# Each attention layer of a graph network in one pass instead of three stages

## The diff under test

The three stages of a layer become one, `build_gat`. GpSimd gathers unit u into one of 24 row buffers (a ring, part of it in the memory of `m_src`, which is kept in HBM meanwhile). Eight units are a block of 32 chunks. Once a block's logits are there, its softmax is run in eight parts, one per slot, with a running maximum handed from block to block and the tile's accumulated sums rescaled where a node goes on. Sixteen slots after its gather a unit is weighted in place (on VectorE, before on GpSimd) and summed. The one-hot matrices are built twice, in bf16, the second widened to f32 by ScalarE; a_r is kept as three bf16 parts. `gathered`, `logits` and `exps` in HBM are dropped. Below are added and kept lines only.

```diff
+B = 32
+BU = B // U
+NB = C // B
+RU = 3 * BU
+LAG = 2 * BU
+CH = RU // BU
+UNITS = C // U
...
+def slots(eng, slot, last):
+    for g in range(RU):
+        slot(Turn(eng, 0), g)
+    with eng.Fori(1, WHOLE) as i:
+        turn = Turn(eng, i)
+        for g in range(RU):
+            slot(turn, g)
+    for s in range(WHOLE * RU, UNITS + last):
+        slot(Turn(eng, 0), s)
...
+def build_gat_flags(nc, T, X):
+    with ExitStack() as ctx:
+        S = Sems(nc, ctx, "gfl")
+        flags_in, counted = S("flags_in"), S("counted")
+        with nc.Block() as block:
+            @block.sync
+            def _(sp):
+                with nc.allow_non_contiguous_dma(reason="the first of the next chunk, once"):
+                    for h in range(HEADS):
+                        for w, a in ((P, 0), (1, P)):
+                            rows = X.reset_dst[a:a + Q].rearrange("(b c e) -> c b e", c=B, e=P)[:, :, 0:w]
+                            sp.dma_start(T.flags[h * B:(h + 1) * B, :, a:a + w], rows).then_inc(flags_in, 16)
+            @block.vector
+            def _(dve):
+                dve.wait_ge(flags_in, 16 * 2 * HEADS)
+                link = chain(dve, counted)
+                for k, any_cut in enumerate((T.any_reset, T.any_end)):
+                    link(nc.vector.tensor_reduce(any_cut[:, :], T.flags[:, :, k:P + k], AX.X, ALU.min))
+                    link(nc.vector.tensor_scalar(any_cut[:, :], any_cut[:, :], 0.0, None, ALU.is_lt))
+                nc.vector.tensor_scalar(T.goes_on[:, :], T.flags[:, :, 0], 0.0, None, ALU.is_ge).then_inc(counted, 1)
+                nc.vector.tensor_copy(T.iota_w[:, :, :], spread(T.iota1_f[:, :], U)).then_inc(counted, 1)
+                nc.vector.tensor_copy(T.key_dst[:, :], T.m_dst[:, :, 2]).then_inc(counted, 1)
+                dve.wait_ge(counted, 7)
...
+def build_gat(nc, T, X, name):
...
+        spare = T.m_src[:, :, :].rearrange("p c f -> p (c f)")
+        size = U * ROW
+        rows = [spare[:, k * size:(k + 1) * size].rearrange("p (a c) -> p a c", c=HID + 1) if (k + 1) * size <= C * 4
+                else sb(f"rows{k}", [P, U * HEADS, HID + 1]) for k in range(RU)]
...
+        ps_t = [pb(f"ps_t{k}", (P, 2 * U * P), BF16) for k in range(2)]
+        ps_a = pb("ps_a")
+        ps = [pb(f"ps{h}") for h in range(2)]
+        ps_z = pb("ps_z")
+        ps_m, ps_e = pb("ps_m"), pb("ps_e")
+        ps_row, ps_col, ps_out, ps_ex = ps_m[0:1, 0:2 * P], ps_m[:, 2 * P:2 * P + 2], ps_e[:, P:P + HEADS], ps_e[:, 0:P]
...
+                def slot(i, g):
+                    if (u := unit_of(i, g, 0)) is None:
+                        return
+                    pool.wait_ge(idx_ready, u + 1)
+                    wait_again(pool, summed, u - (RU - 1))
                     pool.sem_inc(pool_step, 1)
                     for j in range(U):
+                        pool.indirect_dma_start(rows[g % RU][:, j * HEADS:(j + 1) * HEADS, :].rearrange("p h c -> p (h c)"),
+                                                None, X.hrow[:, :],
+                                                bass.IndirectOffsetOnAxis(ap=idx[g % 4][:, j:j + 1], axis=0))\
+                            .then_inc(T.moves.sems[g % 4][j], 16)
+                slots(pool, slot, 0)
...
+                def keys(u):
+                    return T.key_dst[:, bass.ds(u * U, U)].unsqueeze(1).broadcast_to([P, P, U])
 
                 def make_hot(i, g):
+                    if (u := unit_of(i, g, 0)) is None:
+                        return
+                    wait_again(dve, hot_turned, u - 1)
+                    nc.vector.tensor_tensor(hot[g % 2][:, :, :], T.iota_w[:, :, :], keys(u), ALU.is_equal)\
+                        .then_inc(hot_ready, 1)
+                def make_z(i, g):
+                    if (u := unit_of(i, g, 0)) is None:
+                        return
+                    b = g // BU
+                    dve.wait_ge(ar_read, u + 1)
+                    wait_again(dve, z_ready, u)
+                    nc.vector.tensor_reduce(ar_e[:, :].rearrange("p (u h) -> p u h", h=HEADS),
+                                            ps_a[:, 0:U * 3 * HEADS]
+                                            .rearrange("p (u k h) -> p u h k", k=3, h=HEADS), AX.X, ALU.add)\
+                        .then_inc(ar_summed, 1)
+                    dve.wait_ge(ar_summed, u + 1)
+                    T.moves.wait(dve, i.i * (RU // 4) + g // 4, g % 4)
+                    if g % BU == 0:
+                        wait_again(dve, pe_at, (block_of(i, g, 0) - CH) * NPE + 1)
+                    nc.vector.tensor_tensor(z[b % CH][:, :, (g % BU) * U:(g % BU + 1) * U].rearrange("p h u -> p u h"),
+                                            rows[g % RU][:, :, HID].rearrange("p (u h) -> p u h", h=HEADS),
+                                            ar_e[:, :].rearrange("p (u h) -> p u h", h=HEADS), ALU.add)\
+                        .then_inc(z_ready, 1)
...
+                def link_block(i, g):
+                    b = block_of(i, g, -BU)
+                    if b is None:
+                        return
+                    zb = z[(g // BU - 1) % CH]
+                    at = [b * NCHAIN + first_of[g % BU]]
+                    def step(ins, settle=True):
+                        at[0] = at[0] + 1
+                        ins.then_inc(chain_at, 1)
+                        if settle:
+                            dve.wait_ge(chain_at, at[0])
+                    def pe(k):
+                        dve.wait_ge(pe_at, b * NPE + k)
+                    resets = T.flags[:, bass.ds(b, 1), 0:P].squeeze(1)
+                    back = slice(None, None, -1)
+                    part = g % BU
+                    if part == 0:
+                        dve.wait_ge(z_ready, b * BU + BU)
+                        step(nc.vector.scalar_tensor_tensor(out=zb[:, :, :], in0=zb[:, :, :], scalar=0.2, in1=zb[:, :, :],
+                                                            op0=ALU.mult, op1=ALU.max))
+                        step(nc.vector.tensor_tensor(zb[:, :, :], zb[:, :, :], repeat(T.m_dst[:, bass.ds(b * B, B), 1], HEADS),
+                                                     ALU.mult), False)
+                    elif part == 1:
+                        pe(1)
+                        step(nc.vector.tensor_tensor_scan(one[:, :], resets, ps_z[:, 0:P], LOW, ALU.add, ALU.max), False)
+                    elif part == 2:
+                        pe(2)
+                        step(nc.vector.tensor_copy(tops[0][:, :, 1:B + 1], ps_row[:, 0:P].rearrange("o (h c) -> o h c", h=HEADS)))
+                        step(nc.vector.tensor_scalar(cuts[0][:, :, 1:B + 1], ps_row[:, P:2 * P].rearrange("o (h c) -> o h c", h=HEADS),
+                                                     NEG, None, ALU.mult))
+                        step(nc.vector.tensor_tensor_scan(runs[0][:, :, :].rearrange("o h c -> o (h c)"),
+                                                          cuts[0][:, :, :].rearrange("o h c -> o (h c)"),
+                                                          tops[0][:, :, :].rearrange("o h c -> o (h c)"), LOW, ALU.add, ALU.max))
+                        step(nc.vector.tensor_copy(handed[0][:, :, :], runs[0][:, :, 0:B]), False)
+                        step(nc.vector.tensor_copy(tops[0][:, :, 0:1], runs[0][:, :, B:B + 1]))
...
+                        step(nc.vector.tensor_tensor(one[:, :], ps_z[:, 0:P], two[:, :], ALU.subtract), False)
+                    elif part == 6:
+                        pe(6)
+                        firsts = ps_row.rearrange("o (k h c) -> o k h c", k=2, h=HEADS)
+                        step(nc.vector.tensor_tensor(drop[:, :], runs[0][:, :, 0], firsts[:, 0, :, 0], ALU.subtract))
+                        step(nc.vector.tensor_tensor(drop[:, :], drop[:, :], firsts[:, 1, :, 0], ALU.mult), False)
+                        step(nc.vector.tensor_scalar(node[:, :], T.iota1_f[0:1, :], T.m_dst[0:1, bass.ds(b * B, 1), 2], None,
+                                                     ALU.is_equal), False)
...
+                def make_again(i, g):
+                    if (u := unit_of(i, g, 1 - LAG)) is None:
+                        return
+                    wait_again(dve, widened, u - 1)
+                    nc.vector.tensor_tensor(again[(g + 1) % 2][:, :, :], T.iota_w[:, :, :], keys(u), ALU.is_equal)\
+                        .then_inc(wide_ready, 1)
+                def rescale(i, g):
+                    if (b := block_of(i, g, -1 - LAG)) is None:
+                        return
+                    tile = tile_at(DVE_T, b * B, 1)
+                    dve.wait_ge(pe_at, b * NPE + 8)
+                    wait_again(dve, added, b * B)
+                    acc = T.acc[:, bass.ds(tile[0] * ROW, ROW)].rearrange("p (h c) -> p h c", h=HEADS)
+                    nc.vector.scalar_tensor_tensor(out=acc, in0=spread(ps_out, HID + 1), scalar=1.0, in1=acc, op0=ALU.add,
+                                                   op1=ALU.mult).then_inc(scaled, 1)
```

(139 more changed lines are left out.)

388 lines of the change are left out of this document (131 added, 257 removed).

## What the kernel has to compute

```python
h = (x @ W).reshape(n, HEADS, HID)
a_l = jnp.einsum('nhc,hc->nh', h, att_l)
a_r = jnp.einsum('nhc,hc->nh', h, att_r)
e = jax.nn.leaky_relu(a_l[src] + a_r[dst], SLOPE) * ew[:, None]
m = jax.ops.segment_max(e, dst, num_segments=n)
m = jnp.where(jnp.isfinite(m), m, 0.0)
ex = jnp.exp(e - m[dst])
s = jax.ops.segment_sum(ex, dst, num_segments=n)
alpha = ex / (s[dst] + 1e-16)
out = jax.ops.segment_sum(h[src] * alpha[:, :, None], dst, num_segments=n)
return out.reshape(n, HEADS * HID) + b
```

## Baseline

| | before |
|---|---|
| time, median of 3 runs | 20304.47 us (20296.23 to 20314.64) |
| span of the profiled execution | 20284.3 us |
| busy share PE, DVE, ACT, POOL | 67%, 56%, 16%, 60% |
| first attention layer: logits, softmax, sums | 2181, 176, 1081 us |
| second attention layer: logits, softmax, sums | 2185, 175, 1075 us |
| DMA share and GB/s in logits, softmax, sums (second layer) | 0.41 and 103, 0.34 and 100, 0.37 and 104 |

### Its profile

The page is one execution under the profiler, slowest core; times in us unless marked ns, Lnnn a source line. Parts: engine busy times, 40 slices in busy tenths (PEclk is TensorE's granted clock), DMA queues, the critical chain, the costliest instruction groups (busy, mean ns, idle before and its releaser), DMA issues. The chain is left out here.

```text
span 20284.3 us, 329820 instructions
## 1 busy us (share of the span) xinstructions
PE 13667.3 (67%) x66511; PEld 10706.7 (53%) x66512; DVE 11400.1 (56%) x33739; ACT 3217.4 (16%) x8768; POOL 12107.4 (60%) x12294
## 2 busy tenths in 40 slices
PE   5777777775666675555466555546379999976666
PEld 2455555554555554444465444435357777743334
DVE  7877778886666632221676222167765555544445
ACT  0111111111111111111001111100034444400000
POOL 0377777776777717777244777724245555347773
PEclk9755555555777755555666555567689999855555
DMA  6133350004333323334333333433223333322223
GB/s 246 51 101 102 101 63 2 2 2 30 79 77 77 74 73 105 104 104 99 103 106 91 105 105 105 100 103 106 77 73 81 81 81 81 60 59 52 52 52 50
DMA packets 1589457, 1629.49 MB, mean 80 GB/s; under 512 B 547407, under 2 KB 1202966, under 8 KB 1574601
## 3 DMA queue, kind: packets, MB, share of 16 engines
q1 hardware_dynamic: 1141067, 946.89, 16.2%
q0 software_dynamic: 366272, 661.64, 15.2%
q10 hardware_dynamic: 82016, 19.87, 0.9%
HBM read 1109.38 MB, written 524.42 MB: 81 GB/s over the span
## 5 line engine op out<-in xcount | busy, mean ns | idle before, releaser
L1265 POOL DMA_INDIRECT ml_rows<-s_h2row,ml_idx x1664 | 1579.5, 949 | 1514.5 <-DVE ml_idx L1284 1116.5
L512 POOL DMA_INDIRECT s_rec_src<-pls_rec,pls_slot x1563 | 1577.6, 1009 | 1237.7 <-ACT pls_rec L524 761.5
L915 POOL DMA_INDIRECT gal_rows<-s_hrow,gal_idx x1664 | 1644.3, 988 | 900.2 <-DVE gal_idx L934 459.0
L1462 POOL DMA_INDIRECT gc_rows<-s_h3row,gc_idx x1664 | 1577.4, 948 | 896.3 <-issue 467.6
L915 POOL DMA_INDIRECT gbl_rows<-s_hrow,gbl_idx x1664 | 1642.5, 987 | 645.6 <-issue 415.1
L778 POOL DMA_INDIRECT mx_rows<-s_xpad,mx_idx x1664 | 1617.0, 972 | 607.0 <-issue 441.9
L512 POOL DMA_INDIRECT s_rec_dst<-pld_rec,pld_slot x1563 | 1564.1, 1001 | 496.7 <-issue 366.4
L1508 PE MATMUL gc_ps<-gc_rows,gc_hot 128*128 128x128 f32 x3328 | 1269.6, 497 | 858.7 <-DMA gc_rows<-s_h3row,gc_idx 456.3
L1508 PEld LDWEIGHTS gc_ps<-gc_rows,gc_hot 128*128 128x128 f32 x3328 | 831.4, 312 | 1296.9 <-DMA gc_rows<-s_h3row,gc_idx 881.3
L622 PE MATMUL pls_ps_at<-pls_table,pls_lo_hot_t 128*128 128x98 f32 x3126 | 1039.4, 449 | 451.6 <-ACT pls_table L530 450.9
L622 PE MATMUL pld_ps_at<-pld_table,pld_lo_hot_t 128*128 128x98 f32 x3126 | 1031.0, 446 | 455.1 <-ACT pld_table L530 454.0
(11 more groups left out here) (384 smaller groups left out, 34537.3 us busy)
## 6 DMA issues: line engine op xcount, KB each, us to landing
s_rec_src<-hist_zeros SPq DMA_DIRECT2D x104, 1056.0 KB, 25.0
s_gathered<-gal_rows SPq DMA_DIRECT2D x416, 264.0 KB, 2.7
gas_rows<-s_gathered SPq DMA_DIRECT2D x416, 264.0 KB, 2.7
s_gathered<-gbl_rows SPq DMA_DIRECT2D x416, 264.0 KB, 2.7
gbs_rows<-s_gathered SPq DMA_DIRECT2D x416, 264.0 KB, 2.7
ml_attr<-s_rec_src SPq DMA_DIRECT2D x416, 256.0 KB, 2.8
pls_rec<-in_edge_attr_dram SPq DMA_DIRECT2D x390, 256.0 KB
mx_reset<-s_reset_src SPq DMA_DIRECT2D x416, 128.0 KB, 3.0
```

The source lines that it names most:

```text
L512: pool.indirect_dma_start(target[:, :], bass.IndirectOffsetOnAxis(ap=slot[g][:, j:j + 1], axis=0), rec[g][:, j, :], None).then_inc(T.moves ...
L915: pool.indirect_dma_start(rows[g][:, j, :, :].rearrange("p h c -> p (h c)"), None, X.hrow[:, :], bass.IndirectOffsetOnAxis(ap=idx[g][:, j: ...
L1265: pool.indirect_dma_start(rows[g][:, j, :], None, X.h2row[:, :], bass.IndirectOffsetOnAxis(ap=idx[g][:, j:j + 1], axis=0))\
L1462: pool.indirect_dma_start(rows[g][:, j, :], None, X.h3row[:, :], bass.IndirectOffsetOnAxis(ap=idx[g][:, j:j + 1], axis=0))\
```

## A guess before measuring

VectorE and TensorE waiting on each other were to set the pace: 4.0 + 3.1 = 7.1 us a unit, two layers 6.1 ms, plus 40 us for flags: 0.73 ms less, 19580 us, 8 in 10 between 18850 and 20250.

## On the chip

Change in run time: -2.5%.

The kernel takes 19801.04 us (median of 4 runs, 19799.19 to 19808.43) against 20301.69 us before (4 runs): a ratio of 0.9754, with a 95% interval of 0.974 to 0.9768.

A forecast was written before the change was run, and what follows sets the result against it.

The forecast's parts named there:

- The removed work: In both attention layers, 6.87 ms together before: the gathered rows' store and reload and the middle stage are dropped.
- the floor of a perfect overlap: In the attention layers: sums wholly hidden under gathers would leave 5.25 us a unit, which was not expected.
- The ring: In each layer: TensorE sums after VectorE's adds and weighting, then reads what VectorE awaits; 7.1 us a unit.
- VectorE's term: VectorE's part of the 7.1 us a unit in the merged layers, taken as 4.0 us.
- the block chain: On VectorE in the merged layers: some 22 small operations a block, about 0.9 us a unit.
- TensorE's term: TensorE's part of the 7.1 us a unit: 3.1 us, from eight passes 1.7, bf16 work 0.8, handoffs 0.6.
- All that stands around the passes: On TensorE in each unit, beside the eight matmul passes: about 0.8 us of bf16 work and 0.6 of handoffs.
- the first and last slots: At each layer's head and tail: cheap slots, with which a layer takes about 3.05 ms.
- What is paid before the layers: Ahead of the attention layers: 40 us allowed for loading the flags, nothing else.
- The way to slower: Register arithmetic and settled waits stretch a unit past 8.1 us; at 8.5 the kernel takes 20700 us; slower 0.11.

## Afterwards

### Why the prediction was right, and where it missed

**The main cause of the outcome** is that gathers and sums now run at the same time, at a pace set by a ring of waits between VectorE and TensorE. A layer is 416 units, each of four chunks of 128 edges. The two attention layers took 8.26 us a unit in three stages (5.25 for gathers and logits, 0.42 for the softmax, 2.58 for the sums) and take 7.33 us in the steady part of the second layer and 7.43 in that of the first: 642 us less with the node stage between them, of which 145 us were spent again before the layers. It isn't the halved DMA traffic: with seven eighths of the store and reload of the gathered rows cut out of the three-stage kernel the time stayed (ratio 0.9995, 0.9985 to 1.0005), and with all of it put back into the one-pass kernel the time rose by only 130 us. The change also makes the one-hot builds cheaper (two of 0.42 us a unit, where the stages had one of 0.70 and two of 0.53); no run puts the old ones back, so their part in the gain is not shown.

**The removed work.** The prediction took the two layers at 6.87 ms before and 5.25 us a unit as the floor of a perfect overlap. The second came out a little lower: with TensorE's order changed so that it reads a_r, the target's term of the logits, one unit ahead of the sums, the layers ran at 5.15 us a unit, with GpSimd's gathers as the limit.

**The ring.** The prediction said that TensorE sums only after VectorE's adds and weighting, and only then turns the next one-hot and reads what VectorE waits for, so that a unit takes 7.1 us instead of 5.25: 4.0 us of VectorE and 3.1 of TensorE. The order was right: VectorE stood idle 2.48 us a unit until TensorE's read, and taking only that read out from behind the sums made the kernel 18078.48 us, 1723 us faster than the changed one. The size was 0.2 us too small in the second layer and 0.3 in the first, and the miss lies in VectorE's term. In the second layer's steady part TensorE's share, from the end of a weighting to the next logits step, is 3.00 us on average where 3.1 was taken, and VectorE's is 4.33 where 4.0 was taken. The adds alone account for it, with 1.16 us of work and 0.79 us of idle time before them, 1.95 instead of 1.5; the one-hot build in this term measured 0.42 us instead of 0.35. The weighting (0.68 against 0.70) and the block chain (0.80 us of work against 0.9 with its gaps) were near.

That TensorE's term came out nearly right was in part luck, as two errors in it cancelled. The eight passes measured 2.12 us from first to last where 1.7 was taken: that figure was the busy time of eight passes in the old sums stage, where the granted clock was 0.70; in the one pass TensorE is busy for 44% of the time and the clock stood at 0.50, its lower level of 1.2 GHz, and the passes' mean grew from 388 to 446 ns. All that stands around the passes measured 0.88 us instead of 1.4. The layers took 3.12 and 3.10 ms where 3.05 each was foretold, 119 us more in all. The slower pace alone would make some 230 us over 832 units, but the first and last slots of a layer cost 46 us in the second layer and 33 in the first, where the forecast had left 96 each.

**What is paid before the layers.** This is the step that failed. The prediction allowed 40 us for loading the flags and put everything else at nothing. The flags themselves were priced about right: 43 us pass from the first issue of their DMAs (7569.14) to the last operation of their stage (7611.92), with VectorE 30.8 us idle until they landed, and 14 us in two reductions over them.

```profile
L953 DVE TENSOR_REDUCE any_reset<-flags 128x52 bf16<-128x6656 bf16 x1 | 7.1, 7086 | 30.8 <-DMA flags<-s_reset_dst 30.8
```

Of the flags' DMAs the half that fetches the first flag of the next chunk moves single two-byte elements. The Trainium skill, page "DMA: Bandwidth & Descriptors", section "Rules for kernel authors", says that a strided or non-contiguous last dimension becomes one descriptor per element and should be rearranged. The trace agrees in the count: 6656 packets of 2 bytes, one for each element, started between 7573.0 and 7592.7 us, beside 6656 of 256 bytes between 7570.1 and 7591.9. No run here loads one half without the other, so which of them makes the load slow is not shown.

But the stretch with the flags grew by 62 us, since the first gather waits for more. VectorE makes its index behind the clearing of `acc` and the splitting of a_r into parts, which take 14 us together and start 4 us after the flags' stage:

```profile
7615.88 10.84 DVE L1044 MEMSET acc<- 128x12936 f32 x1 [3.96 <-issue]
...
7630.54 0.94 POOL L1036 DMA_INDIRECT m_src<-s_hrow,ga_idx  x1 [437.74 <-DVE ga_idx L1062]
```

In three stages `acc` was cleared at the head of the sums (11.15 us at 9839.52), inside the layer's time. The second layer pays this too: the stretch before it grew from 111 to 123 us.

The larger part is a copy that was not priced at all: `m_src` lends its memory to the ring of row buffers, and its copy to HBM was put at the head of ScalarE's queue in the segment-max stage. Issuing it took 133.43 us of that queue, behind a load of `m_dst` that landed 135.6 us after its issue, and the stage took 83 us more. With that store alone moved to the end of the stage the kernel took 19722.81 us, 78 us less.

So the layers took 119 us more than forecast, the stretch with the flags 22, the segment-max stage 83, the node stage between the layers 12, and 11 us stand elsewhere: 247 us in the profiled executions. Of these, 18 us are not in the measured times, as the profiled execution of the kernel before was that much shorter than its median, and 9 us are the forecast's rounding (its terms give 19571 and not 19580). That leaves the 221 us between the predicted 19580 us and the measured 19801, with 1 us of rounding.

**The way to slower.** Register arithmetic and settled waits were named as what could stretch the ring past 8.1 us a unit. The 0.79 us of idle time before the adds, whose addresses come from registers, fit that, but the ring stayed at 7.33 to 7.43 us. Such time can take back gains made elsewhere: with the second one-hot build moved into VectorE's idle time the wait at the logits fell by 0.33 us a unit and the idle time before the adds rose by 0.17, so the kernel gained 116 us and not the 330 expected. That the build had covered part of the register loads is the reading, and no run tests it alone.

### What to carry to other kernels

When stages are merged, write down each engine's order in a slot and follow who waits for whom around it: an operation that another engine waits for belongs ahead of the long work that nobody needs yet. Here one line of TensorE's order was worth 1.7 ms, over three times the gain of the merge. Work that moves in front of a stage's first gather, such as clearing an accumulator, has to be in the sum. A large DMA that is only there to free memory must not stand ahead of a queue's first work, and bytes that hide under another limit are worth little when dropped: nothing measurable in the three stages (for seven eighths of them), 130 us in the one pass.

### What the runs showed of the hardware that was not expected

- A DMA issue can block its engine for long: the store of `m_src` (3328 KB), issued from ScalarE right behind a load that took 135.6 us to land, held that queue for 133.43 us and landed after 142.6 us; issued at the end of the stage it landed in 9.3 us.
- The idle time of VectorE before adds whose addresses come from registers was 0.79 us a unit, 0.85 with 33 KB each way a unit of DMA traffic beside it and 0.96 with 264 KB. The gathers' issue, at 944 to 945 ns, did not change with either.
- Gathers took 979 to 987 ns to issue where GpSimd was the limit (5.15 us a unit) and 944 to 945 ns where it waited for indices; in the three-stage kernel's logits stage they took 987 ns, and 992 with seven eighths of the store and reload cut out. What makes the difference stays open, but it isn't these bytes.
